# Decoder layer with a gated delta-rule attention: scores normalised group by group, value taps ahead of them, gate projection ahead of the norm sums, and the last substitution shared

## The diff under test

In every period: the factors on GpSimd are gone. VectorE scales each score bank in four operations, one for each quad of sequences, that multiply by the column factor and by the row's scalar at once. All three taps of the last value head stand ahead of this. The first gate projection of the head before stands ahead of the norm sums in TensorE's program. GpSimd's sum of squares moves to the start of a period, one period later.

Once, at the end: GpSimd does the first 11 steps of the last substitution and VectorE the other 20, with the outputs of head 14 added in between and the blocks p1, p2 after it. The absolute sums of the ternary weights go from VectorE to ScalarE, the ternary passes from VectorE to GpSimd (three for each weight, in place of two), and the weights are waited for one by one.

```diff
+HAND = 11
@@ sync
-                sp.wait_ge(s_p, 16 * NK)
-                sp.dma_start(w1, io["w1"]).then_inc(s_ff, 16)
+                sp.wait_ge(s_kqn, 8 * NK)
+                sp.dma_start(w1, io["w1"]).then_inc(s_ff[0], 16)
@@ gpsimd
-                for s in range(HALF - 1):
+                for s in range(HAND if n.last() else HALF - 1):
...
-            def factors(n):
-
-                pool.wait_ge(s_row, n.lin(1, 1))
-                nc.gpsimd.tensor_tensor(inv2v, inv1v[:, :, :, HALF:], inv_rowsv[:, :, 1, 0:1].unsqueeze(2).broadcast_to(
-                    [P, QUADS, 2, HALF]), ALU.mult).then_inc(s_fac, 1)
-                pool.wait_ge(s_fac, n.lin(2, 1))
-                nc.gpsimd.tensor_tensor(inv1.rearrange("p (g u) -> p g u", g=QUADS),
-                                        inv1.rearrange("p (g u) -> p g u", g=QUADS), inv_rowsv[:, :, 0, 0:1].broadcast_to([P, QUADS, 2 * SEQ]), ALU.mult).then_inc(s_fac, 1)
-
             def period(n, before=None, two=None):
-                factors(n)
+                if two is not None:
+                    sum_squares(two)
                 if not n.last():
                     split(n.next())
                 substitute(n)
-                if before is not None:
-                    sum_squares(before)
...
             schedule(pool, period)
+            pool.wait_ge(s_sub, SUBS * NK)
+            sum_squares(Step(NK - 2))
+
+            def ternary(i):
+                w = (w1, w2)[i].rearrange("p a b -> p (a b)")
+                out = (w1q.rearrange("p k f -> p (k f)"), w2q[:].rearrange("p f d -> p (f d)"))[i]
+                pool.wait_ge(s_wt, 2 + 3 * i)
+                nc.gpsimd.tensor_scalar(wtmp, w, wsum[:, 4 + i:5 + i], None, ALU.is_le).then_inc(s_wt, 1)
+                pool.wait_ge(s_wt, 3 + 3 * i)
+                nc.gpsimd.tensor_scalar(w, w, wsum[:, 2 + i:3 + i], None, ALU.is_ge).then_inc(s_wt, 1)
+                pool.wait_ge(s_wt, 4 + 3 * i)
+                nc.gpsimd.tensor_tensor(out, w, wtmp, ALU.subtract).then_inc(s_wt, 1)
+
+            ternary(0)
             sum_squares(Step(NK - 1))
+            ternary(1)
@@ scalar
             copy_values(Step(NK - 1), range(4))
+            act.wait_ge(s_kq, NK)
+            for i, w in enumerate((w1, w2)):
+                act.wait_ge(s_ff[i], 16)
+                if i:
+                    act.wait_ge(s_wts, 1)
+                nc.scalar.activation(wtmp, w.rearrange("p a b -> p (a b)"), ACT.Abs, accum_out=wsum[:, i:i + 1]).then_inc(s_wts, 1)
@@ vector
+            def substitute(n, subs):
+
+                for s in subs:
+                    c, r = s // 2 + 1, HALF - 1 - s
+                    a_col = sub_a[:, s:s + 1, s + 1:].broadcast_to([P, c, r])
+                    x_row = sub_x[:, 0:c, s:s + 1].broadcast_to([P, c, r])
+                    dve.wait_ge(s_sub, n.lin(SUBS, 2 * s))
+                    nc.vector.tensor_tensor(sub_t[:, 0:c, 0:r], a_col, x_row, ALU.mult).then_inc(s_sub, 1)
+                    dve.wait_ge(s_sub, n.lin(SUBS, 2 * s + 1))
+                    nc.vector.tensor_tensor(sub_x[:, 0:c, s + 1:], sub_x[:, 0:c, s + 1:], sub_t[:, 0:c, 0:r],
+                                            ALU.subtract).then_inc(s_sub, 1)
+
+            def final_substitution(n):
+
+                substitute(n, range(HAND, 21))
+                add_out(Step(NK - 2), (0,))
+                substitute(n, range(21, 25))
+                add_out(Step(NK - 2), (1,))
+                substitute(n, range(25, HALF - 1))
+                add_out(Step(NK - 2), (2, 3))
+                for r in range(REP):
+                    p_blocks(n, r, range(QB))
...
             def normalize(n):
 
-                dve.wait_ge(s_fac, n.lin(2, 2))
+                dve.wait_ge(s_row, n.lin(1, 1))
                 dve.wait_ge(s_kq, n.lin(1, 1))
-                nc.vector.tensor_tensor(kq1[:], kq1[:], inv1, ALU.mult).then_inc(s_kqn, 1)
-                nc.vector.tensor_tensor(kq2[:, 0:QUADS * 2 * HALF], kq2[:, 0:QUADS * 2 * HALF], inv2, ALU.mult).then_inc(s_kqn, 1)
+                for half, (kq, inv) in enumerate(((kq1v, inv1v), (kq2v, inv1v[:, :, :, HALF:]))):
+                    for q in range(QUADS):
+                        nc.vector.scalar_tensor_tensor(kq[:, q], kq[:, q], inv_rowsv[:, q, half, 0:1], inv[:, q],
+                                                       ALU.mult, ALU.mult).then_inc(s_kqn, 1)
...
                 inverse_rows(n)
-                convolve(n, 3, (2, 1))
+                convolve(n, 3)
                 normalize(n)
                 diagonal_blocks(n)
-                convolve(n, 3, (0,))
                 lower_blocks(n)
...
-                if before is not None:
+                if n.last():
+                    gate_output(before, 0)
+                    gate_output(before, 1)
+                elif before is not None:
...
             schedule(dve, period)
-            add_out(Step(NK - 2))
+            final_substitution(Step(NK - 1))
             thresholds()
-            ternary(0)
             right_side(Step(NK - 1))
-            ternary(1)
@@ tensor, period
+                if before is not None:
+                    project_z(before, (0,))
                 sums(n)
                 project(n, (6, 7))
                 if before is not None:
-                    project_z(before, (0, 1))
+                    project_z(before, (1,))
```

More of the change, by code:

```diff
@@ L171, in program @@
         sumsv = sums_bank[:].rearrange("p (g c t) -> p g c t", g=QUADS, c=2)
-        inv1, inv_rows, inv2 = rn[:, 0, 0:512], rn[:, 0, 512:768], rn[:, 0, 768:1024]
+        inv1, inv_rows = rn[:, 0, 0:512], rn[:, 0, 512:768]
         inv1v = inv1.rearrange("p (g c t) -> p g c t", g=QUADS, c=2)
         inv_rowsv = inv_rows.rearrange("p (g h s) -> p g h s", g=QUADS, h=2)
-        inv2v = inv2.rearrange("p (g c t) -> p g c t", g=QUADS, c=2)
         scr_a = nc.dram_tensor("scr_a", (PARTS, QB, HALF, HALF), F32).ap()
@@ L204, in program @@
         s_row = sem("s_row")
-        s_fac = sem("s_fac")
         s_kqn = sem("s_kqn")
@@ L224, in program @@
         s_op, s_opa = sem("s_op"), sem("s_opa")
-        s_ff, s_tl = sem("s_ff"), sem("s_tl")
+        s_ff, s_tl = [sem(f"s_ff{i}") for i in range(2)], sem("s_tl")
         s_sst, s_rst, s_x1 = sem("s_sst"), sem("s_rst"), sem("s_x1")
@@ L294, in tail_loads @@
             def tail_loads():
-                sp.wait_ge(s_p, 16 * NK)
-                sp.dma_start(w1, io["w1"]).then_inc(s_ff, 16)
+                sp.wait_ge(s_kqn, 8 * NK)
+                sp.dma_start(w1, io["w1"]).then_inc(s_ff[0], 16)
                 sp.wait_ge(s_silu, UNITS * NK)
-                sp.dma_start(w2, io["w2"]).then_inc(s_ff, 16)
+                sp.dma_start(w2, io["w2"]).then_inc(s_ff[1], 16)
                 sp.dma_start(xres[:], io["x"].rearrange("(t p) d -> p t d", p=P)).then_inc(s_tl, 16)
@@ L515, in square @@
                 if n.at_least(1):
-                    act.wait_ge(s_kqn, n.lin(2))
+                    act.wait_ge(s_kqn, n.lin(8))
                 nc.scalar.activation(rn[:, blk, h * BANK:(h + 1) * BANK], qk[:, blk, h * BANK:(h + 1) * BANK],
@@ L734, in thresholds @@
             def thresholds():
[L736 to L743, removed]
@@ L744, in thresholds @@
-                dve.wait_ge(s_wts, 2)
                 dve.wait_ge(s_wtq, 2)
                 nc.vector.tensor_scalar(wsum[:, 2:4], kq1[:, 0:2], 1.0 / (D * FF), 0.7, ALU.mult, ALU.mult).then_inc(s_wt, 1)
-                dve.wait_ge(s_wt, 3)
+                dve.wait_ge(s_wt, 1)
                 nc.vector.tensor_scalar(wsum[:, 4:6], wsum[:, 2:4], -1.0, None, ALU.mult).then_inc(s_wt, 1)
[L750 to L756, removed]
+            def substitute(n, subs):
[8 more added lines that the diff above has]
+                                            ALU.subtract).then_inc(s_sub, 1)
@@ L781, in normalize @@
             def normalize(n):
-                dve.wait_ge(s_fac, n.lin(2, 2))
+                dve.wait_ge(s_row, n.lin(1, 1))
                 dve.wait_ge(s_kq, n.lin(1, 1))
-                nc.vector.tensor_tensor(kq1[:], kq1[:], inv1, ALU.mult).then_inc(s_kqn, 1)
-                nc.vector.tensor_tensor(kq2[:, 0:QUADS * 2 * HALF], kq2[:, 0:QUADS * 2 * HALF], inv2, ALU.mult).then_inc(s_kqn, 1)
+                for half, (kq, inv) in enumerate(((kq1v, inv1v), (kq2v, inv1v[:, :, :, HALF:]))):
+                    for q in range(QUADS):
+                        nc.vector.scalar_tensor_tensor(kq[:, q], kq[:, q], inv_rowsv[:, q, half, 0:1], inv[:, q],
+                                                       ALU.mult, ALU.mult).then_inc(s_kqn, 1)
             def diagonal_blocks(n):
                 dec = decay[:, n.lin(1)]
-                dve.wait_ge(s_kqn, n.lin(2, 2))
+                dve.wait_ge(s_kqn, n.lin(8, 8))
                 if n.at_least(1):
@@ L1149, in project_out @@
                         if u >= 2:
-                            pe.wait_ge(s_wt, 3)
+                            pe.wait_ge(s_wt, 1)
                     elif u >= 2:
```

(2 more changed lines are left out.)

## The computation

```python
# block 1: 16 key heads, 32 value heads, width 128
q, k, v, z = split(x @ W_qkvz.T);  b, a = split(x @ W_ba.T)
q, k, v = silu(causal_conv4(q, k, v))
beta = sigmoid(b);  g = -exp(A_log) * softplus(a + dt_bias)
q, k = l2norm(q), l2norm(k)                 # x * rsqrt(sum(x*x) + 1e-6)
for t in range(64):                         # each sequence and value head
    state = state * exp(g[t])
    delta = beta[t] * (v[t] - k[t] @ state)
    state = state + outer(k[t], delta)
    o[t] = q[t] @ state
o = o * rsqrt(mean(o*o) + eps) * (1 + norm_w) * silu(z)   # mean over 4096
x = x + o @ W_out.T
# block 2: softmax over d of (q.T @ ctx) * scale, then applied to ctx
# block 3: w_q = sign(w) * (abs(w) >= 0.7 * mean(abs(w)))
x = x + gelu(ln(x) @ w1_q.T + b1) @ w2_q.T + b2
```

## Baseline

| what | value |
| --- | --- |
| time, median of 3 | 887.69 us |
| the profiled execution: its time, its span | 888.58 us, 886.5 us |
| mean granted TensorE clock | 0.948 |
| busy: TensorE, VectorE, GpSimd, ScalarE | 86%, 72%, 61%, 57% of the span |
| L785, L786, VectorE, scaling of a score bank, 512 and 256 columns | 0.70 us, 0.42 us |
| L381, L383, GpSimd, a multiplication and a subtraction of the substitution | 0.370 us, 0.388 us (means of 496) |
| L409, GpSimd, sum of squares, 128x1024, twice a period | 2.39 us |
| L772, VectorE, a convolution tap | 0.726 us |
| L831, VectorE, first of the right sides: in one period, and five periods later | at 478.63 us, at 699.93 us |

### Profiler output for the unedited kernel

How to read it: one execution, slowest core, us unless ns; L and a number is a source line. 1 busy time by engine, 2 the same in 40 slices (tenths; PEclk the granted TensorE clock), 3 DMA queues, 4 the chain that set the end, 5 groups by cost and what they waited for, 6 DMA issues and landing times. The chain is left out here.

```text
span 886.5 us, 16233 instructions
## 1 busy us (share of the span) xinstructions
PE 758.6 (86%) x4818; PEld 606.8 (68%) x4818; DVE 634.1 (72%) x1212; ACT 507.5 (57%) x903; POOL 538.5 (61%) x1098
## 2 busy tenths in 40 slices
PE   5967969998999899989998999899989998656788
PEld 4535556877777778776877787778777776555368
DVE  4999399776777677767676767686768675736684
ACT  3676737583848384838483848384838483111762
POOL 4514758585858585858585858585858584831200
PEclk9987989999999999999999999999999999868879
DMA  3102130404040404040404040404040303610001
GB/s 116 33 0 61 24 97 13 108 15 106 14 105 12 106 15 104 13 106 12 106 12 107 12 107 12 107 12 107 12 107 13 84 14 84 237 31 0 1 1 48
DMA packets 119794, 50.38 MB, mean 57 GB/s; under 512 B 104656, under 2 KB 109008, under 8 KB 119376
## 3 DMA queue, kind: packets, MB, share of 16 engines
q1 hardware_dynamic: 119760, 49.96, 23.5%
HBM read 40.51 MB, written 9.44 MB: 56 GB/s over the span
## 5 line engine op out<-in xcount | busy, mean ns | idle before, releaser
L381 POOL TENSOR_TENSOR sub_t<-sub_a,sub_x 128x126 f32<-128x126 f32 (+22 forms) x496 | 183.5, 370 | 170.8 <-DMA sub_a<-scr_a 133.2
L772 DVE SCALAR_TENSOR_TENSOR arena<-bank,w_tap,arena 128x504 f32<-128x504 f32 (+2 forms) x384 | 254.4, 726 | 17.7 <-ACT arena L495 14.7
L383 POOL TENSOR_TENSOR sub_x<-sub_x,sub_t 128x126 f32<-128x126 f32 (+22 forms) x496 | 192.2, 388 | 38.9
L1016 PE MATMUL bank<-x_hi,w_split 128*128 128x512 f32 x512 | 193.3, 426 | 9.1 <-DVE p L820 5.2
L1016 PEld LDWEIGHTS bank<-x_hi,w_split 128*128 128x128 f32 x512 | 99.9, 195 | 47.9 <-DVE arena L772 12.6
L1160 PE MATMUL bank<-w_out,core 128*128 128x256 f32 x512 | 119.5, 382 | 1.6 <-DVE core L847 1.5
L495 ACT ACTIVATE arena<-bank,w_tap 128x512 f32<-128x512 f32 x128 | 86.1, 686 | 56.0 <-PE bank L1016 55.9
L1016 PE MATMUL bank<-x_hi,wz_split 128*128 128x512 f32 x256 | 92.7, 426 | 29.3 <-DVE arena L772 29.3
L1160 PEld LDWEIGHTS bank<-w_out,core 128*128 128x128 f32 x512 | 95.7, 190 | 16.6 <-DVE core L847 1.7
L531 ACT ACTIVATE z<-bank 128x512 f32<-128x512 f32 x64 | 36.6, 597 | 118.1 <-PE bank L1016 117.9
L1016 PE MATMUL bank<-x_lo,w_split 128*128 128x512 f32 x256 | 102.8, 402 | 0.0
(11 more groups left out here) (153 smaller groups left out, 1417.7 us busy)
## 6 DMA issues: line engine op xcount, KB each, us to landing
w_raw<-in_w_qkv SPq DMA_DIRECT2D x16, 512.0 KB, 4.6
sub_a<-scr_a SPq DMA_DIRECT2D x32, 256.0 KB, 3.8
w_out<-in_w_out SPq DMA_DIRECT2D x16, 257.0 KB, 4.1
wz_raw<-in_w_z SPq DMA_DIRECT2D x16, 256.0 KB, 3.6
sub_x<-in_eye SPq DMA_DIRECT2D x16, 256.0 KB, 2.8
scr_a<-a_diag SPq DMA_DIRECT2D x16, 256.0 KB, 3.5
scr_x<-sub_x SPq DMA_DIRECT2D x32, 128.0 KB, 2.9
xinv<-scr_x SPq DMA_DIRECT2D x64, 64.0 KB, 2.2
```

What stands on the lines that cost most here:

```text
L381: nc.gpsimd.tensor_tensor(sub_t[:, 0:c, 0:r], a_col, x_row, ALU.mult).then_inc(s_sub, 1)
L383: nc.gpsimd.tensor_tensor(sub_x[:, 0:c, s + 1:], sub_x[:, 0:c, s + 1:], sub_t[:, 0:c, 0:r], ALU.subtract).then_inc(s_sub, 1)
L772: ins = nc.vector.scalar_tensor_tensor(out, pre, w_tap[n.slot][:, blk * TAPS + tap:blk * TAPS + tap + 1], out, ALU.mult, ALU.add)
L1016: ins = mm(out, split[:, a, col(kc)], x[:, kc, x_cols], start=(k == 0), stop=(k == len(terms) - 1))
```

## Measured

The changed kernel takes 862.35 us, the median of 4 runs (861.49 to 864.32), against 886.99 us for the kernel before in the same series (median of 4, 884.85 to 888.3): 24.6 us less, where 49 were forecast, and outside the range of 824 to 860 us. The profiled execution took 861.49 us, its span is 859.7 us, 26.8 us less than before.

What follows compares the result with a forecast made beforehand. The prediction took TensorE to set the pace of the repeating stage, at 44.3 us a period, with the substitution chain limiting the gain. It summed 888 - 41 (repeating stage) - 8 (end) = 839 us, range 824 to 860.

Steps and rivals of the forecast that it cites:

- TensorE sets the pace: Repeating stage: TensorE was taken to set the period, at 44.3 us, standing still in two places.
- waits for the taps: Before the last two gate projections: TensorE's wait for VectorE's value taps, 2.1 us a period, should vanish.
- the squares: Before the sums: TensorE's wait for the squares, 1.2 us a period, should be filled by the moved gate projection.
- 2.8 us a period: Repeating stage: the gain taken, below the 3.4 us the substitution chain allows; over 14.5 periods, 41 us.
- The normalisation in eight pieces: VectorE in each period: eight small normalising operations cost an estimated 2.0 us for 1.1, off TensorE's path.
- a chain two periods long: Substitution chain in the repeating stage: its slack and 1 us of earlier start limit the gain to 3.4 us a period.
- slack of 5.7 us: Between the inverses landing and the solve: about 5.7 us to spare over two periods.
- the slow projections: After TensorE's first wait: projections at about half speed, 0.42 us a product against 0.23, cost some 1.5 us more.
- 8 us less were forecast: End of the kernel: net 8 us less, from the earlier last substitution and what GpSimd's ternary passes may give back.
- The shared substitution: Last substitution: VectorE does the last 20 of 31 steps, estimated 0.3 us an operation, ending 8 to 10 us earlier.
- GpSimd's ternary passes may give back 1 or 2 us: End of the kernel, before the last sum of squares: a loss of 1 or 2 us from these passes.

## Looking back

### Why the prediction was wrong: the period closes through GpSimd and the DMA queue, and the end got longer

The forecast was 839 us, 49 less than before: 41 in the repeating stage, 8 at the end. Measured were 862.35 us, 24.6 less; in the profiled spans 26.8, of which 30.1 come from the repeating stage (2.0 us of its start taken off) and -3.3 from the end.

**The main cause of the gain.** In the kernel before, a closed way through the substitution (a chain from an operation to the same one a period later) set the period: the last step of one substitution, then GpSimd's sum of squares (4.9 us) and factors (1.7), VectorE's normalisation and diagonal blocks, the DMAs to DRAM and back (8.2), and 27.7 us up to the issue that sends the next result out, 44.46 us in all. The change takes the sum of squares and the factors out of it. With the sum of squares alone moved behind the factors, and nothing else of the change, the kernel took 864.72 us, a ratio to the kernel before of 0.9719 (0.9679 to 0.9759) against 0.9728 for the whole change, and its period was 42.49 us against 42.35. With the last value taps put back behind the diagonal blocks the ratio was 0.9779 (0.9738 to 0.982), 0.5% over the whole change and with overlapping intervals.

**"TensorE sets the pace": wrong, and this is the first step that failed.** TensorE was the busiest engine (86%), and its waits for the taps (2.1 us a period) and the squares (1.2) were read as the period's cost. The first was only the place where the closed way reached TensorE: with the sum of squares alone moved it fell from 23.1 to 3.5 us between 200 and 680 us, with the taps where they were; and the wait for the squares stayed at 13.5 us there while the period fell by 2 us. In the changed kernel both waits vanished, as was forecast, and a wait of 1.8 us a period for the inverses came instead.

**2.8 us a period were forecast: too much; 2.1 came.** The normalisation in eight pieces took 1.89 us, as estimated (2.0), and the diagonal blocks were ready earlier. But they are issued by the sync queue behind the fetches of the inverses, so that the leg from the issue of one substitution's result to the issue of the next blocks fell from 8.52 to 6.31 us and no further; the blocks lie ready for 3.0 us. The forecast had the substitution only as a chain two periods long, from the blocks to the solve, with 3.4 us a period to give, and left this one-period way out. With the blocks sent from ScalarE's queue the kernel took 856.92 us, a ratio of 0.9657 (0.9612 to 0.9702), some 6 us less, with a period of 41.97 us: there a way two periods long, over TensorE's program and the substitution, holds it, so that 2.5 us a period was the most that came (44.46 to 41.97). Of the 0.9 us between, a part is that the forecast took its slack of 5.7 us from one period; in the next one of the kernel before, the fetches start at 508.78 us and the solve at 517.50, 1.2 us less. It took the slow projections from that same period too, at 1.5 us a period: from their first one to the solve are 4.44 us there (469.82 to 474.26) and 3.08 in the next (514.42 to 517.50), and so they alternate, 0.7 us a period. In the changed kernel part of that comes back before the solve: of the twelve solves between 150 and 650 us (the first 16 matmuls of each), all of which waited, nine take 2.05 us and three 3.31 to 3.64.

**The end: 8 us less were forecast, 3.3 more came.** The shared substitution gave what was forecast, 8 to 10 us: the last solve starts 9.1 us sooner behind the last diagonal blocks, with VectorE's operations at 0.19 to 0.30 us (estimated 0.3). But not all of it is VectorE's speed. The 24 us that these 20 steps took on GpSimd hold some 7 us in four operations that took 1.10 to 2.38 us in place of 0.25 to 0.41, each until a VectorE pass over the weights beside it ended; the change has these passes on ScalarE and GpSimd. One of the four (timeline of the kernel before):

```profile
763.70 2.29 DVE L741 SCALAR_TENSOR_TENSOR arena<-arena 128x2048 f32<-128x2048 f32 x1 [0.55 <-DMA arena<-in_w]
763.87 2.38 POOL L381 TENSOR_TENSOR sub_t<-sub_a,sub_x 128x110 f32<-128x110 f32 x1
```

The step that failed is "GpSimd's ternary passes may give back 1 or 2 us": from the last solve to the end the changed kernel takes 12.4 us more. One comparison takes 5.44 us for 2,048 columns on GpSimd and the subtraction 4.5, so that the last sum of squares ends 6.8 us behind its input instead of 2.4; TensorE waits 4.05 us for it and then runs at the granted clock of 0.50 for a while; and VectorE's residual operations lose 5.1 us over four tiles beside the passes. With the passes back on VectorE the kernel took 852.27 us, a ratio of 0.9582 (0.9549 to 0.9616), 13 us less than the changed kernel, and 99.3 us from the last solve to the end.

The Trainium skill, "SBUF — State Buffer", section "Who interferes with whom", says that a VectorE operation with two inputs in SBUF contends with a GpSimd operation that reads SBUF, for ports that one of them locks for itself. The trace agrees for GpSimd's subtraction: a VectorE operation of 0.45 us took 4.66 and ended 0.3 us after it. Beside GpSimd's comparison with a scalar, which ran from 772.44 to 777.88 us, the same operation took 1.32 us at 775.11 and 0.45 at 777.02, so that the measurement doesn't bear the rule out for every pair.

The Trainium skill, "GPSIMD Engine Reference", section "Engine selection", calls GpSimd roughly line-rate for operations with one input and about two times slower than VectorE for those with two. Measured were 5.44 us for the comparison with one input, more than the 4.5 us of the subtraction with two, and VectorE took 1.34 us for the same comparison, a quarter. The measurement decides.

**What stays open.** Over the profiled runs the period of one and the same stage differs by 0.5 us (42.35, and 42.84 with the ternary passes back on VectorE), so effects of some 6 us and less in that stage aren't resolved: that of making the lower blocks ahead of the diagonal ones (ratio 0.9787, 0.975 to 0.9825), the taps' place, and what the fused normalisation and the moved gate projection give beyond the moved sum of squares; these two were not run alone. Of the 12.4 us at the end, the parts of the wait, the clock and the blocked VectorE operations are read from the trace and were not run apart.

### What to carry to other kernels

In a stage that repeats, look for the closed way whose legs add up to the period, DMA issues and the order of the issuing queue included, before believing the busiest engine: here 8.52 + 3.48 + 4.76 + 27.70 us were the period, and moving the 4.9 us of the sum of squares out of it made it 2 us shorter, until the order of the queue held it. The diagonal blocks waited 3.0 us ready, since their DMA stood in the queue behind fetches that waited for another DMA; with the order turned round, the fetches waited for the blocks and the kernel took 899.85 us. Before giving idle GpSimd time the long elementwise passes of a busy VectorE, ask who waits for GpSimd next and which VectorE operations run beside it.

### What the runs showed of the hardware beyond what was expected

- GpSimd's comparison with a scalar, one input of 128x2048 in f32, takes 5.44 us, its subtraction of two such tensors 4.5 us, and VectorE's comparison 1.27 to 1.34 us.
- A VectorE operation with two inputs in SBUF, 0.45 us alone, took 4.66 us when it began 0.11 us after a GpSimd subtraction of 4.49 us. The other way round, a GpSimd multiplication of some 0.4 us took 2.38 us beside a VectorE operation of 2.29 us with two inputs in SBUF (kernel before, 763.87 us).
- The four inverse fetches take the sync queue 1.93 us to issue in the changed kernel, and 2.74 us in the run in which they stand right behind the issue of the diagonal blocks.
- The granted clock fell to 0.50 behind a wait of TensorE of 4.05 us, and 24 matmuls of 128x256 took 7.90 us for 5.43.
